# Attention of a graph layer: two-tile groups handled in batches of eight tiles, with softmax weights made per edge

## The diff under test

- The groups have two tiles. The counts follow from `cut`: 464 groups, 928 tiles.
- The work goes in 116 batches of four groups (eight tiles). A batch's steps are spread over four periods of each engine's program: scores, maxima and shifts in the first; weights per edge in the second; weighted products in the third; adding in the fourth. The rows' ring holds 32 tiles as before, released by the products.
- The mask of a batch is one VectorE operation of 128 x 1024 with no scale (0 or 1); the matrix `low` brings in the large negative number. ScalarE turns each 128 x 512 half of the score tile into a one-hot matrix, `hotT`.
- The running maximum of four groups comes from one scan, restarted where the block changes (`restart`, made beforehand). The shift of each group and a1 lie in one table `both`. TensorE takes them to the edges (`each`: eight products of 128 x 128 with two columns), so that score, leaky ReLU and exponential are of 128 x 8, and ScalarE builds each tile's weight matrix from mask and weight. No exponential matrix is turned any more.
- A column of ones in the gathered rows makes the denominator part of the product (257 columns), and it lies beside the sum.
- The step that prepares the gather's records also prepares `both` and `restart`.

The diff; in the attention the lines taken out, which are printed above, are left out here.

```diff
-CUT_A = cut(4, 8)
+CUT_A = cut(2, 4)
...
-LOW = -1.0e30
-FLOOR = 1.0e20
+LOW = -(2.0 ** 100)
+AW = 264
+GT8 = 8
+GP8 = 4
+RING = 4
+BODY = 4
...
+def gather_quads(pool, table, rows, records, s_pass, s_rows, s_out):
+    ring = RING * 2
+    for q in range(CUT_A.NT // 4):
+        s = q % ring
+        if q >= ring:
+            pool.wait_ge(s_out, (q - ring + 1) * 2)
+            pool.sem_inc(s_pass, 1)
+        for j in range(4):
+            pool.indirect_dma_start(
+                out=rows[:, s * 4 + j, :], out_offset=None, in_=table,
+                in_offset=bass.IndirectOffsetOnAxis(ap=records[:, q * 4 + j, 0:1], axis=0)).then_inc(s_rows[s], 16)
...
 def attention(nc, m):
     with ExitStack() as stack:
         cx = Ctx(nc, stack, "att", Arena(m.big, m.free, BIG))
...
+        NT, BATCHES = CUT_A.NT, CUT_A.NT // GT8
+        rows = cx.sb("rows", [P, RING * GT8, ROW])
+        key = cx.sb("key", [P, NT + 2 * GT8], BF16)
+        lanes = cx.sb("lanes", [P, P, GT8], BF16)
+        miss = [cx.sb(f"miss{b}", [P, P, GT8], BF16) for b in range(RING)]
+        low = cx.sb("low", [P, P], BF16)
+        hotT = [cx.sb(f"hotT{b}", [P, 4 * P]) for b in range(2)]
+        hot_w = [cx.sb(f"hot_w{b}", [P, P]) for b in range(4)]
+        cmax = [cx.sb(f"cmax{b}", [P, GP8]) for b in range(2)]
+        top = [cx.sb(f"top{b}", [P, GP8]) for b in range(2)]
+        tn = cx.sb("tn", [P, GP8])
+        dm = [cx.sb(f"dm{b}", [P, GP8]) for b in range(2)]
+        scale = [cx.sb(f"scale{b}", [P, GP8]) for b in range(4)]
+        z = cx.sb("z", [P, GT8])
+        lk = cx.sb("lk", [P, GT8])
+        arg = [cx.sb(f"arg{b}", [P, GT8]) for b in range(2)]
+        weight = [cx.sb(f"weight{b}", [P, GT8]) for b in range(2)]
+        minus = [cx.sb(f"minus{b}", [P, GT8]) for b in range(2)]
+        ps_a = [cx.pb(f"ps_a{b}", [P, 4, P]) for b in range(2)]
+        ps_o = [cx.pb(f"ps_o{b}", [P, D + 1]) for b in range(GP8)]
+        ps_e = cx.pb("ps_e", [P, GT8, 2])
+        both = m.both
         s_pass = cx.sem("pass")
...
+        s_rows = [cx.sem(f"rows_in{s}") for s in range(RING * 2)]
         s_ready = cx.sem("ready")
         s_miss = cx.sem("miss")
...
+        s_bc, s_max, s_hotT = cx.sem("bc"), cx.sem("max"), cx.sem("hotT")
+        s_negm, s_dm, s_scale = cx.sem("negm"), cx.sem("dm"), cx.sem("scale")
+        s_each, s_arg, s_weight = cx.sem("each"), cx.sem("arg"), cx.sem("weight")
+        s_minus = cx.sem("minus")
+        s_hot_w, s_out, s_acc = cx.sem("hot_w"), cx.sem("out"), cx.sem("acc")
         s_ch = cx.sem("ch")
         block = stack.enter_context(nc.Block())
+        TURNS = BATCHES // BODY
+        FIXED = 2
+        assert TURNS * BODY == BATCHES and BODY % RING == 0 and NT == BATCHES * GT8
+        def due(i, n, by):
+            i, n = (i, n - by) if n >= by else (i - 1, n - by + BODY)
+            return None if isinstance(i, int) and not 0 <= i < TURNS else (i, n)
         @block.gpsimd
         def _(pool):
...
+            gather_quads(pool, m.table0, rows, m.records, s_pass, s_rows, s_out)
         @block.tensor
         def _(pe):
             pe.wait_ge(s_ready, 1)
...
+            def spread(i, n, h):
+                g = i * BODY + n
+                b, s = n % RING, n % RING * 2 + h
+                wait(pe, s_hotT, g * 2 + (h - 1))
+                pe.wait_ge(s_miss, g + 1)
+                pe.wait_ge(s_rows[s], (i * (BODY // RING) + (n // RING + 1)) * 64)
+                for j in range(4):
+                    k = h * 4 + j
+                    nc.tensor.matmul(ps_a[h][:, j, :], miss[b][:, :, k], low[:], start=True, stop=False)
+                    a2 = rows[:, s * 4 + j, D + 1:D + 2].to_broadcast([P, P])
+                    ins = nc.tensor.matmul(ps_a[h][:, j, :], a2, m.ident[:], start=False, stop=True)
+                ins.then_inc(s_bc, 1)
+            def weigh(i, n, h):
+                s = n % RING * 2 + h
+                for j in range(4):
+                    t = (i * BODY + n) * GT8 + (h * 4 + j)
+                    k = h * 2 + j // 2
+                    u = (i * BODY + n) * GP8 + k
+                    pe.wait_ge(s_hot_w, t + 1)
+                    if j % 2 == 0:
+                        wait(pe, s_acc, u - (GP8 - 1))
+                    ins = nc.tensor.matmul(ps_o[k][:], hot_w[j][:], rows[:, s * 4 + j, 0:D + 1], start=j % 2 == 0,
+                                           stop=j % 2 == 1)
+                    if j % 2 == 1:
+                        ins.then_inc(s_out, 1)
+            def each(i, n):
+                g = i * BODY + n
+                pe.wait_ge(s_hotT, g * 2 + 2)
+                pe.wait_ge(s_negm, g + 1)
+                wait(pe, s_arg, g)
+                for j in range(GT8):
+                    ins = nc.tensor.matmul(ps_e[:, j, :], hotT[j // 4][:, j % 4 * P:(j % 4 + 1) * P],
+                                           both[:, :, bass.ds(g * GP8 + (j // 2 + 1), 1)], start=True, stop=True)
+                ins.then_inc(s_each, 1)
+            def period(i, n):
+                new, mid, old = (due(i, n, by) for by in (0, 1, 2))
+                for h in range(2):
+                    if new:
+                        spread(*new, h)
+                if old:
+                    weigh(*old, 0)
+                if mid:
+                    each(*mid)
+                if old:
+                    weigh(*old, 1)
+            for i in range(FIXED):
+                for n in range(BODY):
+                    period(i, n)
+            with pe.Fori(FIXED, TURNS) as i:
+                for n in range(BODY):
+                    period(i, n)
+            for n in range(2):
+                period(TURNS, n)
+        @block.scalar
+        def _(act):
+            def aim(i, n, h):
+                g = i * BODY + n
+                act.wait_ge(s_minus, g + 1)
+                for j in range(4):
+                    k = h * 4 + j
+                    wait(act, s_out, g * GP8 + (k // 2 - 1))
+                    nc.scalar.activation(hot_w[j][:], miss[n % RING][:, :, k], ACT.Identity, scale=minus[n % 2][:, k:k + 1],
+                                         bias=weight[n % 2][:, k:k + 1]).then_inc(s_hot_w, 1)
+            def keep(i, n, h):
+                g = i * BODY + n
+                act.wait_ge(s_max, g * 2 + (h + 1))
+                wait(act, s_each, g)
+                nc.scalar.activation(hotT[h][:], ps_a[h][:].rearrange("p j e -> p (j e)"), ACT.Copy, scale=-1.0 / LOW, bias=1.0)\
+                    .then_inc(s_hotT, 1)
+            def rescale(i, n):
+                g = i * BODY + n
+                act.wait_ge(s_dm, g + 1)
+                wait(act, s_acc, (g - 3) * GP8)
+                nc.scalar.activation(scale[n % 4][:], dm[n % 2][:], ACT.Exp).then_inc(s_scale, 1)
+            def exponent(i, n):
+                g, b = i * BODY + n, n % 2
+                act.wait_ge(s_arg, g + 1)
+                nc.scalar.activation(weight[b][:], arg[b][:], ACT.Exp).then_inc(s_weight, 1)
+                act.wait_ge(s_weight, g + 1)
+                nc.scalar.activation(minus[b][:], weight[b][:], ACT.Copy, scale=-1.0).then_inc(s_minus, 1)
+            def period(i, n):
+                new, mid, old = (due(i, n, by) for by in (0, 1, 2))
+                if old:
+                    aim(*old, 0)
+                if mid:
+                    rescale(*mid)
+                if old:
+                    aim(*old, 1)
+                if new:
+                    keep(*new, 0)
+                if mid:
+                    exponent(*mid)
+                if new:
+                    keep(*new, 1)
+            for i in range(FIXED):
+                for n in range(BODY):
+                    period(i, n)
+            with act.Fori(FIXED, TURNS) as i:
+                for n in range(BODY):
+                    period(i, n)
+            for n in range(2):
+                period(TURNS, n)
         @block.vector
         def _(dve):
             v = nc.vector
             ch = Chain(dve, s_ch)
             ch.at(0, 6)
...
+            ch.step(v.tensor_copy(lanes[:], m.lane_row[:].unsqueeze(2).to_broadcast([P, P, GT8])))
             ch.step(v.tensor_copy(key[:, 0:NT], m.records[:, 0:NT, 1]))
...
+            ch.step(v.memset(key[:, NT:NT + 2 * GT8], 0.0))
+            ch.step(v.tensor_scalar(low[:], m.ident[:], LOW, None, ALU.mult))
+            ch.step(v.memset(top[1][:], LOW))
+            ch.link(v.memset(m.acc_all[:], 0.0))
             ch.end(1)
...
+            dve.sem_inc(s_ready, 1)
+            def mark(i, n):
+                g = i * BODY + n
+                wait(dve, s_hot_w, (g - (RING - 1)) * GT8)
+                keys = key[:, bass.ds(g * GT8, GT8)].unsqueeze(1).to_broadcast([P, P, GT8])
+                v.tensor_tensor(miss[n % RING][:], lanes[:], keys, ALU.not_equal).then_inc(s_miss, 1)
+            def highest(i, n, h):
+                g = i * BODY + n
+                dve.wait_ge(s_bc, g * 2 + (h + 1))
+                pairs = ps_a[h][:].rearrange("p (a b) e -> p a (b e)", b=2)
```

(162 more changed lines are left out.)

## The computation

```python
edge_index = jnp.stack([src, dst])
x = x + _L0_gnn_ref(_layernorm(x, axis=-1), edge_index, ...)
...
def _L0_gnn_ref(features, indices, W_layer, b_layer, w_a1, b_a1, w_a2, b_a2):
    n = features.shape[0]
    h = features @ W_layer.T + b_layer
    a1 = (h @ w_a1.T + b_a1)[:, 0]
    a2 = (h @ w_a2.T + b_a2)[:, 0]
    row = indices[0]
    col = indices[1]
    v = jax.nn.leaky_relu(a1[row] + a2[col], negative_slope=0.01)
    m = jax.ops.segment_max(v, row, num_segments=n)
    ev = jnp.exp(v - m[row])
    s = jax.ops.segment_sum(ev, row, num_segments=n)
    att = ev / s[row]
    out = jax.ops.segment_sum(att[:, None] * h[col], row, num_segments=n)
    return out
```

## The kernel as it stood

| | us |
|---|---|
| median of 3 runs | 6694.47 (6690.37 to 6696.04) |
| profiled execution, its own time | 6697.78 |
| span of its profile | 6696.1 |
| busy in the span: TensorE / VectorE / ScalarE / GpSimd | 4954.8 / 3428.6 / 1568.6 / 4251.5 |
| gathers issued by GpSimd (attention and both convolutions), busy | 2676.5 in 2784 issues |
| attention: its first score matmul and its last maximum begin | 959.6 and 2296.1 |

### Profiler output for the unedited kernel

One profiled execution on the slowest core, in us unless ns is written; L12 is line 12 of the kernel. 1 busy time (PEld: TensorE's weight loads), 2 busy tenths in 40 slices (PEclk: granted clock), 3 DMA queues, 4 the chain that ended last, 5 costly groups with the idle time before them and its releaser, 6 DMA issues. The chain is left out here.

```text
span 6696.1 us, 110169 instructions
## 1 busy us (share of the span) xinstructions
PE 4954.8 (74%) x22818; PEld 3366.2 (50%) x22819; DVE 3428.6 (51%) x10700; ACT 1568.6 (23%) x3647; POOL 4251.5 (63%) x4380
## 2 busy tenths in 40 slices
PE   5688977777777433999946887777787887733992
PEld 3453336666666333999943333333433333323992
DVE  7687666666666661111145555554555555463115
ACT  0005654444444212555510000000000000001551
POOL 5777627777777556777765777777377777702003
PEclk7768989999999756999976666666766666655996
DMA  4100014444444632111133333334333333442113
GB/s 148 37 1 1 1 43 107 106 106 106 105 106 105 87 111 97 37 37 37 37 130 105 104 105 105 105 105 100 100 105 105 105 105 105 101 127 79 36 36 124
DMA packets 309052, 569.16 MB, mean 85 GB/s; under 512 B 99544, under 2 KB 204338, under 8 KB 307520
## 3 DMA queue, kind: packets, MB, share of 16 engines
q0 software_dynamic: 189424, 409.56, 24.3%
q1 hardware_dynamic: 96048, 136.12, 6.0%
q10 hardware_dynamic: 23328, 21.24, 0.9%
HBM read 469.64 MB, written 96.96 MB: 85 GB/s over the span
## 5 line engine op out<-in xcount | busy, mean ns | idle before, releaser
L519 POOL DMA_INDIRECT all_big<-table,all_big x2784 | 2676.5, 961 | 1121.6 <-issue 845.7
L747 PE MATMUL conv_ps_o<-all_big 128*128 128x256 f32 x3520 | 1774.0, 615 | 468.0 <-DMA all_big<-table,all_big 219.9
L747 PEld LDWEIGHTS conv_ps_o<-all_big 128*128 128x128 f32 x3520 | 794.5, 277 | 1446.9 <-DVE all_big L758 1128.1
L767 DVE TENSOR_TENSOR all_big<-all_big,conv_ps_o 128x256 f32 x1760 | 741.4, 421 | 1090.4 <-PE conv_ps_o L747 977.1
L193 POOL DMA_INDIRECT list_b<-first_place_b x831 | 811.7, 977 | 304.9 <-issue 261.7
L193 POOL DMA_INDIRECT list_a<-all_big x449 | 453.9, 1011 | 185.6 <-issue 140.7
L589 PE MATMUL att_ps_o<-all_big 128*128 128x256 f32 x2048 | 528.7, 405 | 35.6 <-DVE all_denom L643 34.3
L758 DVE TENSOR_SCALAR all_big<-all_lane_row,all_big 128x128 f32<-128x128 f32 x1760 | 526.7, 299 | 14.3 <-issue 14.2
L1189 POOL DMA_INDIRECT all_big<-results,all_out_gather x150 | 161.3, 1075 | 523.8 <-PEq L1890 437.9
L603 PE MATMUL att_ps_a<-all_ident_h,all_big 128*128 128x128 bf16 x1024 | 232.2, 227 | 291.7 <-DMA all_big<-table,all_big 262.2
L589 PEld LDWEIGHTS att_ps_o<-all_big 128*128 128x128 f32 x2048 | 399.7, 206 | 88.5 <-DVE all_denom L643 36.6
(11 more groups left out here) (301 smaller groups left out, 6352.3 us busy)
## 6 DMA issues: line engine op xcount, KB each, us to landing
all_big<-table,all_big POOLq DMA_INDIRECT x2784, 2.8
slots<-all_big SPq DMA_DIRECT2D x1, 13568.0 KB
ea_x<-slots SPq DMA_DIRECT2D x106, 128.0 KB
results<-ea_y ACTq DMA_DIRECT2D x106, 128.0 KB
list_b<-first_place_b POOLq DMA_INDIRECT x831, 2.2
table<-all_big SPq DMA_DIRECT2D x50, 256.0 KB
all_big<-in_e0w SPq DMA_DIRECT2D x1, 8192.0 KB
all_big<-in_e0w SPq DMA_DIRECT2D x2, 4096.0 KB, 16.9
```

Of the source, the lines that this page charges most:

```text
L519: pool.indirect_dma_start(out=rows[s][:, j, :], out_offset=None, in_=table, in_offset=bass.IndirectOffsetOnAxis(ap=records[:, u * G + j, 0 ...
L747: ins = nc.tensor.matmul(ps_o[p][:], onehot[p][:, j, :], rows[s][:, j, :], start=j == 0, stop=j == G - 1)
L767: v.tensor_tensor(acc, acc, ps_o[s % 2][:], ALU.add).then_inc(s_acc, 1)
```

## A guess before measuring

The prediction took GpSimd's gathers, one per tile, to bound the attention: 6694.5 - 123.6 for 96 fewer gathers + 12 for preparation and drain = 6583 us. It predicted 6585 us, 8 times in 10 between 6560 and 6655.

## On the chip

The kernel now needs 2.2% less time.

The kernel after the change takes 6547.28 us (median of 4 runs, 6543.70 to 6552.11) against 6692.98 us for the kernel before on the same chip: ratio 0.9782, 95% interval 0.9766 to 0.9797. Its profiled execution has a span of 6548.1 us, 148.0 us less than that of before.

A forecast was written before the change was run, and what follows sets the result against it.

The forecast's parts named there:

- The direction: Whole kernel: faster, with chance 0.84, against 0.03 within 0.2% and 0.13 slower.
- the bound: Attention: bound by GpSimd, which issues one gather per tile, one every 1.287 us.
- the main term: Attention: 96 of 1,024 gathers taken away at 1.287 us each, 123.6 us less.
- the gathers' pace would stay: Attention, GpSimd: the change leaves each gather as it was, one every 1.287 us.
- The preparation: Preparation of the tables: longer, costing about 6 us against the saving.
- The drain: End of the attention: about 6 us more, as a batch's last products come two periods after its rows.
- the 123.6 us: Attention: forecast saving from 96 fewer gathers at 1.287 us each.
- the other engines keep pace: Attention: they keep 10.3 us per batch; TensorE needs 9.1 us, VectorE some 8, ScalarE less.
- the products with two columns: Attention, TensorE: eight per batch need 16 float32 weight loads and passes at 0.16 us each, 2.6 us.
- the mask: Attention, VectorE: one mask operation per batch, about 1.2 us.
- the granted clock: TensorE: clock granted at 0.94 before, expected to be no less after.
- The forecast danger: Attention: waits through TensorE, VectorE and ScalarE stretch a batch to 12 us, about 6775 us; 0.13 for slower.

## Afterwards

### Why the prediction was too cautious

**The direction, the bound and the main term were right.** The prediction held that GpSimd's gathers, one for each tile of 128 edges, set the attention's time, and that 96 fewer of them carry the gain. With 1,024 instead of 928 tiles put back into the new pipeline, the kernel took 134.8 us more (6661.6 against 6526.9 us; in both of these kernels unused slots fetch different rows and not all the same one, so that the added, empty tiles cost no more than others). Of the 134.8 us, 120.1 lie between the first and the last gather (1285.2 against 1165.1 us) and 15.1 in the sorting before it. The smaller count of gathers is the main cause of the measured 146 us.

**That the gathers' pace would stay was wrong.** This is the step that failed. The prediction took 1.287 us for each gather from before and carried it over, as the change "leaves each as it was". The pace before held a part that was not the gather's own: 187 of the 1,024 gathers were 0.1 us into their issue while VectorE ran a leaky ReLU of 128 x 512 with both inputs in SBUF. They took 1.162 us in the mean against 0.947, and the 168 of them that were held ended 0.82 us after it. The change computes the leaky ReLU per edge, on 128 x 8, so this wide operation is gone; the wide mask that is left overlaps 42 gathers so, and holds 30. All time above 946 ns a gather sums to 40.8 us before and 8.6 after: 32 us of gain that the prediction did not have. That something held gathers could be read ahead, from a gather with a mean of 961 ns, a median of 946 and a maximum of 1406. The run that shows the cause: with one of the leaky ReLU's two inputs moved to PSUM, and all 1,024 gathers and the old pipeline left, the mean gather fell from 986 to 947 ns and the kernel by 37.1 us (6664.3 against 6701.4 us). The Trainium skill, on the page SBUF — State Buffer, section Who interferes with whom, says that "A DVE instruction with two SBUF inputs contends with a GpSimd instruction that reads SBUF", as the second input comes through a shared interface. The traces agree: 1.162 us in the mean for gathers beside two SBUF inputs, 0.946 with one of the two moved to PSUM.

**A term was left out: the sorting.** The prediction looked for no gain ahead of the attention. The step that places the edges writes one column for each tile, 928 instead of 1,024, and its product's matmuls fell from 379 to 360 ns in the mean; the load of the sorted list came 15.4 us earlier. With 1,024 tiles in the new pipeline instead of 928 it came 15.1 us later again (936.0 against 920.9 us, both with different rows in unused slots).

**Two small terms were mis-sized.** The preparation cost 2.9 us more, not 6. The drain cost 13.1 us more, not 6: from the last gather to the next stage it took 40.9 us instead of 27.8. Part of the 40.9 is the slow landing of the last, empty tiles, which all fetch one row: with different rows it was 32.2 us (the kernel before has such tiles too, and its drain was not measured without them). That the rest comes from the two more periods of products and adds behind the last rows is likely, but no run shows it. And 5.8 us were lost in the rest of the program, in pieces of at most 2 us between stage starts; no run looked for their cause, and this part varied between 4387.9 and 4393.2 us in the profiles of the other kernels. With the terms set right, the 123.6 us become 154.4: 96 gathers at the 1.2725 us of after are 122.2, and 32.2 are the holding that ended. The sum is then -154.4 - 15.4 + 2.9 + 13.1 + 5.8 = -148.0 us.

**That the other engines keep pace was right.** The prediction put a batch at 9.1 us on TensorE against 10.3 us of gathers. Its terms held or were high: the products with two columns took 1.84 us instead of 2.6, the mask 0.69 instead of 1.2. Only ScalarE, put below VectorE, came out above it (busy 0.57 against 0.52), as its weight matrices took 0.60 us each. TensorE still waited 168.5 us for rows, and the granted clock was 0.96. The idle time put down to the release of rows rose from 15 to 39 us, but nearly all of the rise is the 0.30 us that stands before any gather. Only five gathers of the kernel after waited longer, 11.6 us together beyond the usual, all in the tail of tiles that fetch one row. In the kernel before it was one, with 13.7 us, and in the kernel after with different rows in the unused slots it was none. Still the room is small: two idle leaky ReLUs of 128 x 512, 1.4 us of VectorE work, added to each batch of the kernel after lengthened the batch from 10.17 to 10.77 us and the kernel by 72 us. The forecast danger, that the ring of waits stretches a batch, begins some 0.8 us of work further on (an estimate from these figures).

**Fewer tiles alone would have been a loss.** With two-tile groups in the old pipeline the kernel took 7112.6 us, 411 us more than before: a group of two tiles took 3.80 us where one of four had taken 3.88, so 464 groups could not be done in the time of their gathers. VectorE's narrow steps and reads of block numbers do not shrink with a group, and two of its steps each stood 0.5 to 0.6 us idle behind such a read. The new pipeline as a whole is what lets the smaller padding pay. Whether it is the handling of four groups at once or the weights made per edge was not shown, as no run has one without the other.

### What to carry to other kernels

Where one engine issues a fixed-cost request per tile, count the tiles first, padding included, and price them by an undisturbed request; a mean above the median can be time that some other engine puts on it, as here, and then a change of that engine's work moves it. Smaller groups cut padding, but here they paid only together with a pipeline that does less for each group. Unused slots should not all point at one row.

### What the runs showed of the hardware

- A gather issued by GpSimd takes 0.946 us, plus 0.30 us to the next. One that begins at least 0.05 us into a VectorE operation with two SBUF inputs ends no sooner than 0.82 us after that operation. If the operation begins less than 0.05 us before the gather, or after it, the gather is not held: 35 leaky ReLUs of before began up to 0.35 us after a gather's start, and those gathers took 0.946 us in the mean. The edge is not quite sharp: of 43 leaky ReLUs of 128 x 512 that were added to the kernel after and began in the 0.05 us before a gather, four held it. Gathers were held by a 128 x 512 float32 scalar_tensor_tensor and by a 128 x 1024 bf16 tensor_tensor; a maximum over PSUM (74 gathers began within one) and a 257-column add from PSUM (161) left it at 945 ns. A second SBUF input is not the only way to hold a gather: the first gather of after began within a 128 x 928 copy from int32 to bf16, with one input, and took 1.38 us.
- The Trainium skill's page SBUF — State Buffer, in its section Who interferes with whom, infers that tensor_tensor does not stall the generation of descriptors, as that needs the write interface. Here it did: 42 gathers beside the 128 x 1024 bf16 mask, a tensor_tensor, took 1.155 us in the mean. The measurement decides, for indirect gathers at least, which also read their indices from SBUF.
- 128 fetches of one and the same row of 1,056 bytes keep the DMA engines busy 0.97 of the time at 78 GB/s; fetches of different rows take 0.38 at 108 GB/s. With 48 empty tiles at the end of the stage, that cost the kernel after about 22 us (an estimate): 6526.9 us without it, against 0.9782 x 6694.6 = 6549 us with it.
- ScalarE takes 0.60 us for a 128 x 128 operation whose input steps over eight bf16 elements, and 0.37 us for one of the same size from PSUM in the first mixture of experts (0.368 us; both write float32). The two are different operations, and no run shows that the stepping makes the difference.
